# Message sums of a GNN's edge loop: fp32 products on two 64-column halves in place of split fp32r products

**Trace summary.** The page is one execution under the profiler, slowest core; times in us unless marked ns, Lnnn a source line. Parts: engine busy times, 40 slices in busy tenths (PEclk is TensorE's granted clock), DMA queues, the critical chain, the costliest instruction groups (busy, mean ns, idle before and its releaser), DMA issues. The chain is left out here.

```text
span 1300.4 us, 19267 instructions
## 1 busy us (share of the span) xinstructions
PE 1235.7 (95%) x6012; PEld 981.3 (75%) x6012; DVE 1018.8 (78%) x1799; ACT 852.0 (66%) x772; POOL 668.0 (51%) x482
## 2 busy tenths in 40 slices
PE   6997999999999999999999999988799987999998
PEld 5775777777777777777777777767587776888886
DVE  3426899999999999999999999876776258757444
ACT  2307999999999999999999999848432102312210
POOL 0057778787788778888888888244400000111000
PEclk8998999999999999999999999989899997999999
DMA  9998877877877788776777887796100620000001
GB/s 291 326 327 179 160 150 160 164 150 145 148 157 156 151 161 163 151 146 139 157 155 156 163 153 145 189 356 263 61 1 1 224 66 1 17 2 2 1 26 56
DMA packets 107195, 182.54 MB, mean 140 GB/s; under 512 B 34994, under 2 KB 44512, under 8 KB 106872
## 3 DMA queue, kind: packets, MB, share of 16 engines
q0 software_dynamic: 70704, 105.14, 42.2%
q1 hardware_dynamic: 29336, 64.35, 14.5%
q10 hardware_dynamic: 7088, 12.20, 2.9%
HBM read 140.68 MB, written 40.78 MB: 140 GB/s over the span
## 5 line engine op out<-in xcount | busy, mean ns | idle before, releaser
L230 POOL DMA_INDIRECT w_raw<-q_dram,idx_all x172 | 336.8, 1958 | 61.5 <-issue 48.0
L1082 PE MATMUL ps_x<-wA_hi,hT_hi 128*128 128x512 f32 x668 | 275.0, 412 | 1.3 <-DVE hT_lo L769 1.3
L1082 PE MATMUL ps_x<-wA_hi,hT_lo 128*128 128x512 f32 x668 | 263.8, 395 | 0.0
L1082 PE MATMUL ps_x<-wA_lo,hT_hi 128*128 128x512 f32 x668 | 263.7, 395 | 0.0
L230 POOL DMA_INDIRECT w_raw<-p_dram,idx_all x176 | 180.0, 1023 | 120.3 <-DMA q_dram<-x 61.8
L1082 PEld LDWEIGHTS ps_x<-wA_hi,hT_hi 128*128 128x128 f32 x668 | 125.3, 188 | 46.8 <-issue 16.4
L1082 PEld LDWEIGHTS ps_x<-wA_hi,hT_lo 128*128 128x128 f32 x668 | 125.2, 187 | 30.7
L1082 PEld LDWEIGHTS ps_x<-wA_lo,hT_hi 128*128 128x128 f32 x668 | 125.3, 188 | 26.6
L778 DVE TENSOR_TENSOR x<-ps_x,b 128x512 f32<-128x512 f32 x167 | 113.8, 682 | 26.1 <-PE ps_x L1082 26.1
L1770 POOL TENSOR_TENSOR tmp_n<-X,gam 128x512 f32<-128x512 f32 x10 | 13.9, 1394 | 228.4 <-DVE t_be L1855 183.6
L762 DVE TENSOR_TENSOR h<-ps_x,h 128x1024 f32<-128x1024 f32 x84 | 98.2, 1207 | 4.1 <-ACT h L948 4.1
(11 more groups left out here) (270 smaller groups left out, 2797.2 us busy)
## 6 DMA issues: line engine op xcount, KB each, us to landing
ea_raw<-in_eaT SPq DMA_DIRECT2D x88, 128.0 KB, 4.7
adj_dram<-adj_sb POOLq DMA_DIRECT2D x42, 210.2 KB, 9.6
adj_dram<-agg_sb ACTq DMA_DIRECT2D x11, 640.5 KB, 13.2
U_lo<-adj_dram SPq DMA_DIRECT2D x10, 640.0 KB, 9.5
adjT_dram<-adjT_sb SPq DMA_DIRECT2D x10, 640.0 KB, 9.8
adjT_rest<-adjT_dram SPq DMA_DIRECT2D x7, 640.0 KB, 9.6
w_raw_g<-in_w SPq DMA_DIRECT2D x4, 1024.0 KB, 7.8
agg_dram<-agg_sb POOLq DMA_DIRECT2D x42, 84.0 KB, 3.7
```

The lines of the kernel that those rows point to most:

```text
L230: g.indirect_dma_start(G[:, slot, c * D:(c + 1) * D], None, rows, bass.IndirectOffsetOnAxis(ap=idx_all[:, i:i + 1], axis=0), **op).then_in ...
L1082: last = t.matmul(ps_x2[c % 2][:, :], h[:, b.slot, e], w[:, k, :], start=(k == 0 and i == 0), stop=(k == KD - 1 and i == 2))
```

**Timings so far.**

| | us | |
|---|---|---|
| median of 3 runs (1296.54 to 1297.44) | 1296.75 | |
| span of the profiled execution | 1300.4 | mean granted clock 0.978 |
| TensorE busy | 1235.7 | 95% |
| TensorE weight loads | 981.3 | 75% |
| VectorE busy | 1018.8 | 78% |
| ScalarE busy | 852.0 | 66% |
| GpSimd busy | 668.0 | 51% |

**Task.**

```python
src, dst = (edge_index[0], edge_index[1])
edge_feat = jnp.concatenate([x[src], x[dst], edge_attr], axis=-1)
h = mish(edge_feat @ W1 + b1)
messages = mish(h @ W2 + b2)
agg = jax.ops.segment_sum(messages, dst, num_segments=x.shape[0])
u = mish(jnp.concatenate([x, agg], axis=-1) @ W3 + b3)
```

**Modification.** The messages are no longer split: the sums are fp32 products of m2 itself. Each tile's product becomes two, with the one-hot of 64 columns as weights: the first takes feature columns 0 to 255 and writes PSUM partitions 0 to 63, the second takes 256 to 511 and writes partitions 64 to 127. The copy out of PSUM and the DMA to DRAM follow this layout; the DMA now adds 64 rows in place of 42, and the one-hot is zero outside the window. The sums move from behind the fourth part of the second product to between its second and third. The counts of adjacency leave PSUM by VectorE in place of ScalarE, except in the drain. The splits are also taken out of the drain.

```diff
-            agg_sb = sb("agg_sb", [P, 2, D], F32, edges)
+            agg_sb = sb("agg_sb", [P, 2, HD], F32, edges)
...
-        m_hi, m_lo = sb("m_hi", [P, TE * D], F32R, ctx), sb("m_lo", [P, TE * D], F32R, ctx)
-        inv, keyT = sb("inv", [P, TE, NB], F32, ctx), sb("keyT", [P, TE, NB], F32, ctx)
+        winT, keyT = sb("winT", [P, TE, NB], F32, ctx), sb("keyT", [P, TE, NB], F32, ctx)
         oh_win = sb("oh_win", [P, 2, TE, P], F16, ctx)
-        oh_winr = sb("oh_winr", [P, 2, TE, P], F32R, ctx)
+        oh_rows = sb("oh_rows", [P, 2, TE, HC], F32, ctx)
...
-                    g.dma_start(agg_dram[bass.ds(row, W), :], agg_sb[0:W, b.slot, :], accum_op=ALU.add).then_inc(agg_summed, 16)
...
-            v.scalar_tensor_tensor(keyT[:, :, :], inv[:, :, :], FAR, relT[:, :, :], ALU.mult, ALU.add).then_inc(dve, 1)
+            v.scalar_tensor_tensor(winT[:, :, :], winT[:, :, :], FAR, relT[:, :, :], ALU.mult, ALU.add).then_inc(dve, 1)
             dve_.wait_ge(dve, p * 6 + 5)
-            v.scalar_tensor_tensor(keyT[:, :, :], qT[:, :, :], float(W), keyT[:, :, :], ALU.mult, ALU.add).then_inc(dve, 1)
+            v.scalar_tensor_tensor(keyT[:, :, :], qT[:, :, :], float(W), winT[:, :, :], ALU.mult, ALU.add).then_inc(dve, 1)
...
-            def message_high(b, half):
-
-                if b.real():
-                    c = half_of(half)
-                    if half == 0 and b.at(-1).real():
-                        dve_.wait_ge(agg_ready, b.at(-1).count(1))
-                    dve_.wait_ge(m2_ready, b.count(2, half + 1))
-                    v.tensor_copy(m_hi[:, c], m2[:, b.slot, c]).then_inc(mhi_ready, 1)
-
-            def message_low(b, half):
-
-                if b.real():
-                    c = half_of(half)
-                    dve_.wait_ge(mhi_ready, b.count(2, half + 1))
-                    v.tensor_tensor(m_lo[:, c], m2[:, b.slot, c], m_hi[:, c].bitcast(F32), ALU.subtract).then_inc(mlo_ready, 1)
...
-                    v.tensor_scalar(oh_winr[:, b.slot, e, :], iota_src[:, 0:P], relT[:, e, i], None, ALU.is_equal).then_inc(
+                    v.tensor_scalar(oh_rows[:, b.slot, e, :], iota_src[:, 0:HC], winT[:, e, i], None, ALU.is_equal).then_inc(
...
-                    v.tensor_copy(agg_sb[:, b.slot, :], ps_agg[:, :]).then_inc(agg_evac, 1)
+                    v.tensor_copy(agg_sb[:, b.slot, :], ps_agg[:, 0:HD]).then_inc(agg_evac, 1)
+
+            def evac_adj(b):
+
+                if b.real():
+                    if b.at(-2).real():
+                        dve_.wait_ge(adj_summed, b.at(-2).count(16))
+                    dve_.wait_ge(adj_ready, b.count(1))
+                    v.tensor_copy(adj_sb[:, b.slot, :], ps_adj[:, 0:NC]).then_inc(adj_evac, 1)
...
-                message_high(s.at(-2), 0)
-                message_high(s.at(-2), 1)
                 split_edge_attr(s.at(2))
                 count_one_hots(s.at(1), 0)
                 one_hots(s.at(-1), 0)
@@ -849,14 +842,13 @@
                 window_sums(s.at(-3))
                 count_one_hots(s.at(1), 2)
                 one_hots(s.at(-1), 2)
+                evac_adj(s)
                 count_one_hots(s.at(1), 3)
                 one_hots(s.at(-1), 3)
-                message_low(s.at(-2), 0)
                 x2_of(s, 1)
                 h1_of(s.at(1), 0)
                 h1_of(s.at(1), 1)
                 x2_of(s, 2)
-                message_low(s.at(-2), 1)
                 x2_of(s, 3)
...
-                        act.wait_ge(mlo_ready, b.at(-2).count(2))
+                        act.wait_ge(agg_ready, b.at(-2).count(1))
...
-                evac_adj(s)
...
             def sums(b):
                 if b.real():
                     pe.wait_ge(oh_ready, b.count(TE))
-                    pe.wait_ge(mlo_ready, b.count(2))
+                    pe.wait_ge(m2_ready, b.count(2))
                     if b.at(-1).real():
                         pe.wait_ge(agg_evac, b.at(-1).count(1))
                     for k in range(b.tiles()):
-                        for i, m in enumerate((m_hi, m_lo)):
-                            last = t.matmul(ps_agg[:, :], oh_winr[:, b.slot, k, :], m[:, cols(k)], start=(k == 0 and i == 0),
-                                            stop=(k == b.tiles() - 1 and i == 1))
+                        for j in range(2):
+                            last = t.matmul(ps_agg[j * HC:(j + 1) * HC, 0:HD], oh_rows[:, b.slot, k, :], m2[:, b.slot, k * D + j * HD:k * D + (j + 1) * HD],
+                                            start=(k == 0), stop=(k == b.tiles() - 1))
                     last.then_inc(agg_ready, 1)
...
                 second(s, 0)
                 adjacency(s)
                 second(s, 1)
+                sums(s.at(-2))
                 second(s, 2)
                 second(s, 3)
-                sums(s.at(-2))
```

More of the change, by code:

```diff
@@ L33 @@
 WQ = W * NQ
+HC, HD = P // 2, D // 2
 MAXPASS = -(-N // W)
@@ L37 @@
 assert all(i * PER_W >> 16 == i // W for i in range(N))
-assert WQ <= P <= NC and NP <= NQ * NC
+assert WQ <= P <= NC and NP <= NQ * NC and W <= HC
 EXACT = 4096
@@ L207, in gnn @@
             prepare_programs, prepared = prepare(nc, sb, pb, prep_sem, ident, eps_col, half_pi, relT, srcT, qT, idx_all, base_f, base_i, npass, iota_src,
-                    X, w_raw, agg_sb[:, 0, :], h1, wA_hi, wA_lo, w3_hi, w3_lo, wc_hi, wc_lo, b2, b3, x, src, dst, w0a, w0b, w0c, b01, w02, b02, w03, b03,
+                    X, w_raw, agg_sb[:, :, :].rearrange("p u d -> p (u d)"), h1, wA_hi, wA_lo, w3_hi, w3_lo, wc_hi, wc_lo, b2, b3, x, src, dst, w0a, w0b, w0c, b01, w02, b02, w03, b03,
                     p_dram, q_dram, z0_dram, xT_dram, agg_dram, adj_dram, zero_out, zero_agg, p_in, q_in, eaT, ea_raw, ea_in, x2)
@@ L573, in edge_phase @@
         (x2_evac, dve, pre_ready, sig1, atan1, t1_ready, h1_ready, hi_ready, lo_ready, x2_ready, sig2, atan2, t2_ready,
-         m2_ready, mhi_ready, mlo_ready, oh_ready, adj_ready, adj_evac, agg_ready, agg_evac, ea_hi, ea_ready,
+         m2_ready, oh_ready, adj_ready, adj_evac, agg_ready, agg_evac, ea_hi, ea_ready,
          shifted, turn, pass_free, key_ready, zx_out, zx_ready) = [
@@ L577, in edge_phase @@
                 "x2_evac", "dve", "pre_ready", "sig1", "atan1", "t1_ready", "h1_ready", "hi_ready", "lo_ready", "x2_ready",
-                "sig2", "atan2", "t2_ready", "m2_ready", "mhi_ready", "mlo_ready", "oh_ready", "adj_ready", "adj_evac",
+                "sig2", "atan2", "t2_ready", "m2_ready", "oh_ready", "adj_ready", "adj_evac",
                 "agg_ready", "agg_evac", "ea_hi", "ea_ready", "shifted", "turn",
@@ L702, in sum_window @@
                     row = first_row(b)
-                    g.dma_start(agg_dram[bass.ds(row, W), :], agg_sb[0:W, b.slot, :], accum_op=ALU.add).then_inc(agg_summed, 16)
+                    g.dma_start(agg_dram[bass.ds(row, HC), :].rearrange("w (j d) -> j w d", j=2), agg_sb[:, b.slot, :],
+                                accum_op=ALU.add).then_inc(agg_summed, 16)
             def one_pass(p):
@@ L728, in keys @@
             v.tensor_copy(base_i[:, :], base_f[:, :]).then_inc(shifted, 1)
-            v.tensor_scalar(inv[:, :, :], relT[:, :, :], float(W), None, ALU.is_ge).then_inc(dve, 1)
+            v.tensor_scalar(winT[:, :, :], relT[:, :, :], float(W), None, ALU.is_ge).then_inc(dve, 1)
             dve_.wait_ge(dve, p * 6 + 3)
-            v.scalar_tensor_tensor(inv[:, :, :], relT[:, :, :], 0.0, inv[:, :, :], ALU.is_lt, ALU.add).then_inc(dve, 1)
+            v.scalar_tensor_tensor(winT[:, :, :], relT[:, :, :], 0.0, winT[:, :, :], ALU.is_lt, ALU.add).then_inc(dve, 1)
             dve_.wait_ge(dve, p * 6 + 4)
-            v.scalar_tensor_tensor(keyT[:, :, :], inv[:, :, :], FAR, relT[:, :, :], ALU.mult, ALU.add).then_inc(dve, 1)
+            v.scalar_tensor_tensor(winT[:, :, :], winT[:, :, :], FAR, relT[:, :, :], ALU.mult, ALU.add).then_inc(dve, 1)
             dve_.wait_ge(dve, p * 6 + 5)
-            v.scalar_tensor_tensor(keyT[:, :, :], qT[:, :, :], float(W), keyT[:, :, :], ALU.mult, ALU.add).then_inc(dve, 1)
+            v.scalar_tensor_tensor(keyT[:, :, :], qT[:, :, :], float(W), winT[:, :, :], ALU.mult, ALU.add).then_inc(dve, 1)
             dve_.wait_ge(dve, p * 6 + 6)
@@ L776, in x2_of @@
                         parts_stored(dve_)
+                    if c == 0 and b.at(-2).real():
+                        dve_.wait_ge(m2_ready, b.at(-2).count(2))
                     dve_.wait_ge(x2_ready, b.count(TE, c + 1))
@@ L873, in last_messages @@
                         v.tensor_tensor(m2[:, last.slot, c], x2[:, last.slot, c], m2[:, last.slot, c], ALU.mult).then_inc(m2_ready, 1)
[L875 to L878, removed]
                     def node_part(r):
@@ L888, in drain @@
                     messages(b3rd, 1)
-                    message_high(b3rd, 0)
-                    message_high(b3rd, 1)
-                    message_low(b3rd, 0)
                     x2_of(last, 0)
-                    message_low(b3rd, 1)
                     x2_of(last, 1)
```

(11 more changed lines are left out.)

**Effect.** The kernel now needs 2.4% more time.

The changed kernel is slower: 1329.93 us median (1327.03 to 1331.68, 4 runs) against 1297.1 us (1296.54 to 1299.81, 4 runs), ratio 1.0239, 95% interval 1.0211 to 1.0266. The profiled executions have spans of 1300.4 and 1328.3 us. They lie 27.9 us apart where the medians lie 32.8 us apart; only the 27.9 us can be divided by stage.

What follows compares the result with a forecast made beforehand. The prediction took TensorE to bound the edge loop: 1296.75 us plus 10 to 18 for longer sums over 42 blocks, minus 1.6 for the end wait, gave 1305 to 1313, taken as 1308 us; range 1287 to 1350 us.

Steps and rivals of the forecast that it cites:

- a wait of 1.6 us at the loop's end: At the edge loop's end, the last sums waited 1.60 us for the split; forecast to go, saving 1.6 us.
- TensorE's term: Edge loop sums on TensorE: 2.11 to 2.29 us a block against 1.87, so 0.24 to 0.42 us more.
- nine steps: TensorE's 16 sum instructions, all but first and last in overlapping pairs: 1.92 to 2.10 us a block.
- the changes of shape: TensorE switching to 64-column halves and back around a block's sums: 0.19 us added to the steps.
- the ninth step: TensorE's sums: first and last instructions run unpaired, making nine steps for 16 instructions, each 0.213 to 0.233 us.
- The forecast of 10 to 18 us for 42 blocks: Edge loop: TensorE's longer sums, 0.24 to 0.42 us more a block, add 10 to 18 us over 42 blocks.
- VectorE's and ScalarE's relief: Edge loop: work removed from VectorE (splits, casts, half a copy) and ScalarE (a copy) opens slack and buys little.
- halves that don't overlap: TensorE's two 64-column halves run without overlap: sums take 3.6 us or more, kernel about 1370 us; no separate chance given.

**Why the time came out so.**

**The main cause, missed.** The changed kernel is 32.8 us slower mainly because its transfer of the sums to DRAM has a form that lands slowly. The prediction counted only TensorE's products and a wait of 1.6 us at the loop's end that would go. Its step that failed is a term that it put at nothing without a reason: the transfer, which it did not price though the change gives it a new form. It adds 128 rows of 1 KB into two halves side by side, in place of 42 rows of 2 KB. The diff of the change shows the line that went; this is the one that came:

```python
g.dma_start(agg_dram[bass.ds(row, HC), :].rearrange("w (j d) -> j w d", j=2), agg_sb[:, b.slot, :],
            accum_op=ALU.add).then_inc(agg_summed, 16)
```

That transfer lands after 9.4 us (median) in place of 3.7 us. In the loop this fits into a block's period: it is 17.54 us with the new transfer and 17.53 to 17.54 us where the changed kernel got plain ones. At the end four of them follow one another, each waiting for the one before, and the next part of the kernel waits for the last: 54.5 us in place of 30.8 us, so that the stretch from the last adjacency products to the load of the sums grew by 22.1 us of the 27.9 us between the two profiles. Put alone into the kernel before, the new transfer made it 27.6 us slower (1326.86 against 1299.28 us); with two plain transfers in its place the changed kernel took 1310.48 us, 11.2 us over the kernel before in place of 32.8 us.

**What in the transfer.** Not its bytes or rows. 128 KB as 64 rows of 2 KB landed in 4.1 us, 128 rows of 1 KB in one transfer to rows below each other in 3.8 us, and the same rows side by side, as two transfers of 64, in 4.1 us (medians). Only the pattern with the two halves as its outermost dimension was slow.

Its packets went few at a time. By the packets' own times in the trace, the 128 packets of 1 KB of one block took 6.8 us from the first start to the last end, with 4 under way at most and 2.3 on average. In the transfer to rows below each other the same number of such packets, of 0.10 us each as here, took 1.6 us, with up to 25 under way and 9.6 on average. This difference of 5.2 us is nearly all of the 5.6 us between the landings. The adjacency counts of the kernel before, with an outermost dimension of 3, had 6 packets under way at most, and their 210 KB landed after 9.6 us.

The small packets fit this. There are 896 under 512 B a block more than with an outermost dimension of 64 or 128 rows (37,632 / 42), and 6 a block more with 42 rows in the kernel before (34,994 - 34,742 = 252). The Trainium skill states the first half of this on its page "DMA: Bandwidth & Descriptors", section "Why a DMA increments its semaphore by 16 and not by 1": with an exception for some direct copies, the descriptor generator takes the largest number of engines up to 16 that divides the slowest dimension of both sides. The packet counts here agree. The profile does not tell the engines apart, so that two of them carried the data is inferred from these counts and from the 4 packets under way. No run had a target of three dimensions with a large outermost one, so the small outermost dimension is told from the interleaving by this inference alone.

**TensorE's term, right but for one step.** The forecast was 2.11 to 2.29 us a block for the sums against 1.87 us: nine steps of 0.213 to 0.233 us and 0.19 us for the changes of shape. The 0.213 us does not follow from the row that the forecast named for it: there 16 fp32 instructions of 128 columns took 3.78 us at half clock, 0.118 us each at full clock and so 0.236 us for 256 columns. A step measured 0.234 us. Measured for the sums were 2.08 us. Leaving out the second half of the products left the section at 1.87 us from its first start to the next product's, as with both halves (1.88 us), so the overlap is complete and the ninth step isn't there. Besides the eight steps, 0.21 us are left for the two changes of shape; how the 2.08 us divide between the two was not measured by itself. The Trainium skill says on its page "TensorEngine Tiling (Array Packing)", under "Key Properties", that a change of the tiling mode drains TensorE; the 0.21 us here agree with a cost of that kind.

The forecast of 10 to 18 us for 42 blocks stands against 9.5 us measured from the first to the last adjacency products, and 11.2 us in the kernel's time once the transfer is plain. The 9.5 us are not all steps of the sums. In 37 periods of the steady loop 0.19 us each make 7.2 us. The third period became 1.2 us shorter, as TensorE's first wait for the split (1.01 us) is gone. The last one became 3.2 us longer, from 15.33 to 18.52 us; the last 0.2 us lie within the last products. In the last period TensorE waits for VectorE's hT_lo; before, then after:

```profile
821.11 0.50 PE L1082 MATMUL ps_x<-wA_hi,hT_hi 128*128 128x512 f32 x1 [1.26 <-DVE hT_lo L769]
```

```profile
826.59 0.49 PE L1049 MATMUL ps_x<-wA_hi,hT_hi 128*128 128x512 f32 x1 [3.13 <-DVE hT_lo L770]
```

After this longer wait the granted clock was 0.50 (1.2 GHz) from 828.1 to 831.5 us, and the products there followed each other by 0.43 in place of 0.23 us. In the run with one plain transfer of 128 rows the wait was 3.1 us as well but the clock stayed at 1.00, and the last period took 17.37 us: so about 1.1 of the 3.2 us are the clock's, 1.9 the wait's and 0.2 the sums'. The sums used to stand at the step's end and gave VectorE time there. All kernels with the sums at the new place had the wait of 3.1 us and all others 1.3 us, but the place was never changed alone, so that it is the cause is argued, not shown.

**VectorE's and ScalarE's relief, right.** It was forecast to buy little. VectorE's busy time fell by 36 us in 200, ScalarE's by 7, while the block's period rose from 17.35 to 17.54 us.

**The wait of 1.6 us at the end, right.** The last sums no longer waited for the split: with plain transfers the stretch from the last adjacency products to the load of the sums took 29.5 us, against 31.0 us before. With the new transfer this gain was lost among 22 us more.

The single figure of 1308 us was near what the change costs without the fault in its transfer (1310.5 us), in part by luck: the steps of the sums cost 8 us over 42 blocks and not 10 to 18, and a longer wait and a lower clock at the last block, which it did not have, made up for that. The measured 1329.9 us lies in the range only because that was left wide for another reason, halves that don't overlap, which did not happen.

**What to carry to other kernels.**

Price each DMA that a change reshapes, even where the engines' work is the question: a new layout in PSUM and SBUF changes how its rows are laid out in the transfer, and a target whose outermost dimension is small (2 here) more than doubled the time to landing. The profile of the kernel before had a sign of this price: its adjacency counts, with an outermost dimension of 3, landed after 9.6 us, while the sums landed after 3.7 us. A slow transfer that hides in a steady loop is paid in full where the loop ends and its successors wait for each other; look there first. When TensorE is full for the whole loop, work taken from VectorE turns into waiting, and only the difference in TensorE's steps counts.

**What the runs showed of the hardware.**

- 16 fp32 instructions of 64 weight columns and 256 moving columns took 1.88 us with both column halves in use, and eight of one half alone took 1.87 us: the second half was free.
- Eight steps on column halves, with the changes of shape before and after, took 2.08 us; eight steps of full products take 1.87 us.
- 128 KB added to DRAM landed after 3.8 to 4.1 us (medians) in three plain forms and after 9.4 to 9.6 us with a pattern of two interleaved halves, in which 896 packets under 512 B came with each. In the drain, beside large loads, the landings of the latter took 8.6 to 18.9 us.
- Of the 128 packets of 1 KB of that pattern at most 4 were under way at a time; in a plain form of the same rows up to 25 were.
